# Weight conversion in half-size blocks, squares on POOL, and one more score group in flight: an 8-core macaron layer

## The chip, the cores and the metric

One Trainium2 chip, 8 cores, the same program on each. A core holds 1024 of the 8192 tokens and all weights, keys and values are read by every core. The metric is the device time of the slowest core, in microseconds (us).

## The reference, cut to what matters

```python
x = x + 0.5 * ffn(layernorm(x))     # 8 experts of rank 16, softmax router
x = x + attention(layernorm(x))     # 32 query heads, 8 K/V heads
x = x + 0.5 * ffn(layernorm(x))
# attention: q = rope(h @ Wq); K, V = kv_cache[block_table] (8192 keys)
#            softmax(q K^T / sqrt(128)) V, then @ Wo
# x: [2, 4096, 4096]; Wq, Wo: [4096, 4096]; all float32
```

There is no mask: each token attends to all 8192 keys of its head group.

## The kernel before

The layer is computed with features on the partitions: X is 32 tiles of 128 x 512 (feature tile x tokens), float32. The 1024 tokens of a core go through the whole layer in two chunks of 512, c = 0 and c = 1. One chunk is: LayerNorm and FFN, LayerNorm, query projection with rotation, attention, output projection, LayerNorm and FFN, store. There are thus six LayerNorms.

Five instruction streams are written out by hand. `Stream.add` appends an operation with its waits and its semaphore; an engine executes its own list strictly in order, so what stands behind a waiting instruction waits as well. POOL's list (`GP`) holds vector operations and the issue of every DMA that casts float32 to bfloat16.

- **LayerNorm** (`emit_LN`, from line 192). For each of 32 tiles: a cast of X to XN (line 200), a square of XN into SQr (line 207), and two matmuls with a matrix of ones, one that sums XN (line 215) and one that sums SQr (line 223). SQr is one buffer: the next square waits until the matmul has read it. Casts and squares alternate between POOL and DVE, the cast of a tile on the one and its square on the other. Then the tiles are normalised, even ones on POOL, odd ones on DVE (lines 262 and 266).
- **Projections** (line 428 for queries, 621 for the output). 32 output tiles of 32 matmuls each. The weights of a tile are two halves of WB, 128 x 2048 bfloat16 each; a half is loaded again as soon as its 16 matmuls are through, and is needed 16 matmuls later. In c = 0 the query projection loads Wq itself with a casting DMA from POOL (line 412). The output projection of both chunks (line 606) and the query projection of c = 1 (line 401) load copies in bfloat16, `wob` and `wqb`, which lie in the chip's memory.
- **Conversion** (`precast_pump`, line 454). These copies are made in c = 0, in 128 blocks, first the 64 of Wo, then the 64 of Wq. POOL issues a casting DMA from the weights into PCB (line 464), SP one from PCB to the copy (line 470). There is one PCB, so the next DMA on POOL waits for the write-back of the last. The pump is called at every 11th flush of a group in the attention stage of c = 0, and what is left of the queue is issued behind that stage. All `wob` blocks must have landed before the output projection's first load.
- **Attention** (`emit_ATT`, from line 499). 8 head groups, each of 4 query heads over 32 groups of 256 keys: 1024 groups in a chunk. A group is two score matmuls (line 517) into psA or psB in turn, one exponential of 128 x 1024 on ACT (line 524) into a slot of PS4, and, in `flush_group`, two row-sum matmuls (line 545) and two context matmuls (line 557). A group is flushed when more than two are pending; the pending ones are flushed at the end of each head group.
- **Keys and values** are four slabs of 2048 keys each in KT and VT. When the last query head of a head group has used a slab, POOL issues the loads of this slab for the next head group (lines 478 and 485), behind whatever stands in its list before.

```python
                if flushctr[0] % 11 == 0:
                    precast_pump(1)
...
            emit_ATT(c, po_qt)
            while pc_queue:
                precast_pump(1)
            emit_WO(c)
            dv_xn = emit_LN(c)
```

Of the kernel before, what the change touches and what calls it, by code (L numbers as in the profile page):

```python
# [8 lines left out]
BF16 = mybir.dt.bfloat16  # L9
# [12 lines left out]
NKEY = 8192  # L22
SLAB = 16
NSLAB = NK // SLAB
NPS = 6
ISQ = 1.0 / math.sqrt(128.0)
SHIFT = 12.0
EPS = 1e-5
# [45 lines left out]
def build_program():  # L74
# [13 lines left out]
    ropc_d = nc.dram_tensor("ropc", [128, TOK], F32, kind="ExternalInput").ap()  # L88
    rops_d = nc.dram_tensor("rops", [128, TOK], F32, kind="ExternalInput").ap()
    y_d = nc.dram_tensor("y", [D, TOK], F32, kind="ExternalOutput").ap()  # L90
    wqb_d = nc.dram_tensor("wqb", [2 * DT, 128, 2048], BF16).ap()
    wob_d = nc.dram_tensor("wob", [2 * DT, 128, 2048], BF16).ap()

    sPE, sPS, sAC, sDV, sPO = (Sem(n) for n in
        ("sPE", "sPS", "sAC", "sDV", "sPO"))
# [14 lines left out]
    with ctx:  # L110
        def sb(name, shape, dt):
            return ctx.enter_context(nc.sbuf_tensor(name, shape, dt))
# [24 lines left out]
        UR = sb("UR", [128, CH], F32)  # L137
        PS4 = sb("PS4", [128, NPS * CH], BF16)
        E8 = sb("E8", [8, CH], BF16)
        PCB = sb("PCB", [128, 2048], BF16)  # L140
        psA = ctx.enter_context(nc.psum_tensor("psA", [128, 1024], F32))
        psB = ctx.enter_context(nc.psum_tensor("psB", [128, 1024], F32))
        pc0 = ctx.enter_context(nc.psum_tensor("pc0", [128, 512], F32))
# [48 lines left out]
        def emit_LN(c):  # L192
# [1 line left out]
            cast_v = {}  # L194
            s2_v = {}
            for i in range(DT):
                ce = DV if (i % 2) else GP
                cs = sDV if (i % 2) else sPO
                cast_v[i] = ce.add(
                    (lambda i=i: lambda e: e.tensor_copy(tile(XN, i), tile(X, i)))(),  # L200
                    waits=[x_state[c][i], free.get(("xn", i))], inc=cs)
                cast_w = (cs, cast_v[i])
                free[("xrd", i)] = cast_w
                sqe = GP if (i % 2) else DV
                sqs = sPO if (i % 2) else sDV
                po_sq_v = sqe.add(
                    (lambda i=i: lambda g: g.tensor_tensor(  # L207
                        SQr[:, :], tile(XN, i), tile(XN, i), ALU.mult))(),
                    waits=[cast_w, free.get(("sq",))], inc=sqs)
                po_sq = (sqs, po_sq_v)  # L210
                w1 = [cast_w]
                if i == 0:
                    w1 += [bw(4), (sDV, dv_const)]
                pe_s1 = PE.add(
                    (lambda i=i: lambda t: t.matmul(  # L215
                        BNK[4], ONES[:, :], tile(XN, i),
                        start=(i == 0), stop=(i == DT - 1)))(),
                    waits=w1, inc=sPE)
                w2 = [po_sq]
                if i == 0:  # L220
                    w2 += [bw(5)]
                pe_s2 = PE.add(
                    (lambda i=i: lambda t: t.matmul(  # L223
                        BNK[5], ONES[:, :], SQr[:, :],
                        start=(i == 0), stop=(i == DT - 1)))(),
                    waits=w2, inc=sPE)
                s2_v[i] = pe_s2
                free[("sq",)] = (sPE, pe_s2)
# [135 lines left out]
        def emit_QT(c, dv_xn, cb_pre):  # L364
# [28 lines left out]
            for i in range(DT):  # L393
                if i == 0 and cb_pre is not None:
                    dghalf = cb_pre
                elif c > 0:
                    dghalf = []
                    for hh in range(2):
                        wsem = sWS0 if hh == 0 else sWS1
                        dg_cb = AC.add(  # L400
                            (lambda i=i, hh=hh: lambda sc: sc.dma_start(
                                WB[:, hh * 2048:(hh + 1) * 2048],
                                wqb_d[2 * i + hh]))(),
                            waits=[free.get(("wb", hh)), pco_done.get("q")],
                            inc=wsem, inc_amt=16)
                        dghalf.append((wsem, dg_cb))
                else:
                    dghalf = []
                    for hh in range(2):
                        wsem = sWB0 if hh == 0 else sWB1  # L410
                        dg_cb = GP.add(
                            (lambda i=i, hh=hh: lambda g: g.dma_start(
                                WB[:, hh * 2048:(hh + 1) * 2048]
                                .rearrange("p (j m) -> p j m", j=16),
                                wq_d.rearrange("(j p) m -> p j m", p=128)
                                [:, hh * 16:(hh + 1) * 16, i * 128:(i + 1) * 128]))(),
                            waits=[free.get(("wb", hh))], inc=wsem, inc_amt=16)
                        dghalf.append((wsem, dg_cb))
# [35 lines left out]
        def precast_pump(n=1):  # L454
            for _ in range(n):
                if not pc_queue:
                    return
                which, blk = pc_queue.pop(0)
                i, hh = blk // 2, blk % 2
                w_d = wo_d if which == "o" else wq_d  # L460
                dst_d = wob_d if which == "o" else wqb_d
                osem = sPCOo if which == "o" else sPCOq
                GP.add(
                    (lambda i=i, hh=hh, w_d=w_d: lambda g: g.dma_start(  # L464
                        PCB[:, :].rearrange("p (j m) -> p j m", j=16),
                        w_d.rearrange("(j p) m -> p j m", p=128)
                        [:, hh * 16:(hh + 1) * 16, i * 128:(i + 1) * 128]))(),
                    waits=[free.get(("pcb",))], inc=sPCI, inc_amt=16)
                v = SY.add(
                    (lambda blk=blk, dst_d=dst_d: lambda s: s.dma_start(  # L470
                        dst_d[blk], PCB[:, :]))(),
                    waits=[(sPCI, sPCI.val)], inc=osem, inc_amt=16)
                free[("pcb",)] = (osem, v)
                pco_done[which] = (osem, v)
# [24 lines left out]
        def emit_ATT(c, po_qt):  # L499
# [32 lines left out]
            def flush_group(item):  # L532
# [6 lines left out]
                for t in range(2):  # L539
# [22 lines left out]
                    if qh == 3 and t == 1 and (j % SLAB) == SLAB - 1:  # L562
                        free[("kvslab", j // SLAB)] = (sPE, pe_ctx)
                        if g + 1 < NG:
                            emit_kv_slab(c, g + 1, j // SLAB, ktv, vtv)
                if flushctr[0] % 11 == 0:
                    precast_pump(1)
                flushctr[0] += 1
                if grp == NK // 2 - 1:
# [17 lines left out]
            for g in range(NG):  # L587
                for qh in range(4):
                    for grp in range(NK // 2):
                        gg, ac_e = emit_scores_group(g, qh, grp)  # L590
                        pending.append((g, qh, grp, gg, ac_e))
                        if len(pending) > 2:
                            flush_group(pending.pop(0))
                while pending:
                    flush_group(pending.pop(0))
            free[("ps4", 0)] = (sPE, sPE.val)

        def emit_WO(c):
            ctx_all = (sDV, dv_ctx[NH - 1])
            pe_last = None  # L600
            for i in range(DT):
                dghalf = []
                for hh in range(2):
                    wsem = sWS0 if hh == 0 else sWS1
                    dg_cb = AC.add(
                        (lambda i=i, hh=hh: lambda sc: sc.dma_start(
                            WB[:, hh * 2048:(hh + 1) * 2048],
                            wob_d[2 * i + hh]))(),
                        waits=[free.get(("wb", hh)), pco_done.get("o")],
                        inc=wsem, inc_amt=16)  # L610
                    dghalf.append((wsem, dg_cb))
# [48 lines left out]
        for c in range(NCH):  # L660
# [18 lines left out]
            dv_xn = emit_LN(c)  # L679
            po_qt = emit_QT(c, dv_xn, cb_pre)  # L680
            if c == 0:
                pc_queue.extend([("o", b) for b in range(2 * DT)])
                pc_queue.extend([("q", b) for b in range(2 * DT)])
            emit_ATT(c, po_qt)
            while pc_queue:
                precast_pump(1)
# [95 lines left out]
```

How the kernel before makes its waits and increments, by code:

```python
    def replay(self, eng):  # L63
        for fn, waits, inc, amt in self.ops:
            for s, v in waits:
                eng.wait_ge(s.h, v)
            if fn is None:
                continue
            instr = fn(eng)
            if inc is not None:
                instr.then_inc(inc.h, amt)
```

## Time and profile before

| what | us |
|---|---|
| median of two timed runs | 5425.07 (5410.85 and 5439.28) |
| profiled execution, its own time | 4872.05 |
| its span on the slowest core (7) | 4870.5 |
| spans of the eight cores | 4819.3 to 4870.5 |

The profiled execution took 4872.05 us, 1.6 us more than its span, and 553 us less than the median of the timed runs. All durations in the rows below come from this one execution, and the stretches named there are counted from its start: attention of c = 0 from 717 to 2068 us, its output projection and the rest of the conversion to 2493, attention of c = 1 from 3135 to 4486. The granted clock of TensorE is given as a share of full speed (1.00 is 2.4 GHz, 0.50 is 1.2 GHz). PE is TensorE, PEld its weight loads, POOL GpSimd, SP SyncE.

### The profile page before, as it was taken

The page shows a single profiled execution, that of the slowest core. Times are in us where ns is not written, and L with a number is a line of the kernel's source. Part 1 is how long each engine was busy: PE and PEld are TensorE (multiplying, and loading weights), DVE is VectorE, ACT ScalarE, POOL GpSimd, SP SyncE. Part 2 cuts the span into 40 slices and gives each one's busy share as a digit, 9 for nine tenths or more (in the row PEclk, how much of TensorE's full clock was granted, in tenths as well). Part 3 has the DMA queues.
Part 4 walks back from the last instruction along what each step waited for, and adds up shares of the span by engine and source line. Part 5 has one row for each costly group of instructions (what it writes and reads, how often), then busy time and mean ns, then how long its engine had stood idle before and what let it go on. Part 6 is the DMA issues. An engine that isn't in the chain of part 4 may idle for free.

```text
span 4870.5 us, 46581 instructions; the slowest of 8 cores (4819.3 to 4870.5 us)
## 1 busy us (share of the span) xinstructions
PE 4116.2 (85%) x17224; PEld 1707.1 (35%) x17224; DVE 655.3 (13%) x937; ACT 2345.0 (48%) x2193; POOL 717.6 (15%) x722
## 2 busy tenths in 40 slices
PE   3667779999999999976734559999999999999995
PEld 0122224444444444422200114444444444444331
DVE  2531110000000000000014543200000000000015
ACT  0000018888888888800000000288888888887000
POOL 4431110111111111000033550000000000000004
PEclk9667779999999999988955559999999999999995
DMA  4168885866776676677834134202220221120432
GB/s 83 18 61 78 77 91 83 118 85 94 111 96 90 95 110 96 103 162 157 173 52 151 18 62 144 98 11 25 35 35 1 35 35 18 17 35 22 135 120 78
DMA packets 616055, 378.54 MB, mean 78 GB/s; under 512 B 549024, under 2 KB 549024, under 8 KB 615840
## 3 DMA queue, kind: packets, MB, share of 16 engines
q0 software_dynamic: 551392, 174.22, 35.2%
q10 hardware_dynamic: 27360, 99.63, 6.3%
q1 hardware_dynamic: 37088, 101.73, 5.6%
q8 instruction: 147, 2.41, 0.2%
q14 instruction: 68, 0.56, 0.0%
HBM read 465.83 MB, written 83.89 MB: 113 GB/s over the span
## 4 chain that ended last, share of the span: by engine, by line
PE 65%; DMA 19%; POOL 7%; issue 4%; ACT 3%; SPq 1%; DVE 1%; POOLq 0%; ACTq 0%; DVEq 0%
PE pc L557 16%; PE pl L545 16%; DMA PCB<-wq 8%; PE psA L517 8%; PE psB L517 8%; PE psA L428 8%; DMA WB<-wq 4%; PE psA L621 4%; DMA wqb<-PCB 4%; POOL XN L266 2%; PE pl L223 2%; POOL TTr L262 2%; POOL SQr L207 2%; ACT PS L524 2%; PE pl L215 1%
## 5 line engine op out<-in xcount | busy, mean ns | idle before, releaser
L524 ACT ACTIVATE PS<-psA,CST 128x1024 bf16<-128x1024 f32 x1024 | 1139.6, 1113 | 934.1 <-PE psA L517 934.1
L557 PE MATMUL pc<-PS,VT 128*128 128x512 bf16 x4096 | 1553.6, 379 | 1.3 <-DMA VT<-vt 1.3
L545 PE MATMUL pl<-PS,ONES 128*128 128x512 bf16 x4096 | 1553.8, 379 | 0.0
L524 ACT ACTIVATE PS<-psB,CST 128x1024 bf16<-128x1024 f32 x1024 | 1140.4, 1114 | 178.4 <-PE psB L517 170.9
L428 PE MATMUL psA<-XN,WB 128*128 128x512 bf16 x2048 | 562.8, 439 | 200.3 <-DMA WB<-wq 126.9
L517 PE MATMUL psA<-QC,KT 128*128 128x512 bf16 x2048 | 610.0, 379 | 30.9 <-ACT PS L524 30.6
L517 PE MATMUL psB<-QC,KT 128*128 128x512 bf16 x2048 | 610.0, 379 | 5.2 <-DVE UR L382 5.2
L621 PE MATMUL psA<-QC,WB 128*128 128x512 bf16 x2048 | 501.5, 407 | 130.2 <-DMA WB<-wob 124.0
L557 PEld LDWEIGHTS pc<-PS,VT 128*128 128x128 bf16 x4096 | 401.0, 98 | 486.1 <-issue 3.6
L545 PEld LDWEIGHTS pl<-PS,ONES 128*128 128x128 bf16 x4096 | 400.9, 98 | 484.5 <-issue 2.0
L244 ACT ACTIVATE G<-RSD,CST 128x512 f32<-128x512 f32 x6 | 4.3, 721 | 1079.4 <-DVE RSD L238 1079.4
L428 PEld LDWEIGHTS psA<-XN,WB 128*128 128x128 bf16 x2048 | 218.3, 109 | 541.4 <-issue 376.3
L580 DVE TENSOR_TENSOR QC<-pc,RSD 128x512 bf16<-128x512 f32 x64 | 44.3, 692 | 2656.7 <-ACT RSD L575 2656.7
L621 PEld LDWEIGHTS psA<-QC,WB 128*128 128x128 bf16 x2048 | 206.1, 103 | 425.6 <-issue 240.1
L517 PEld LDWEIGHTS psA<-QC,KT 128*128 128x128 bf16 x2048 | 196.3, 98 | 286.9 <-issue 60.8
L517 PEld LDWEIGHTS psB<-QC,KT 128*128 128x128 bf16 x2048 | 200.4, 98 | 247.6 <-issue 6.9
L478 POOL DMA_DIRECT2D KT<-kt x64 | 35.9, 561 | 1681.6 <-PE pc L557 1681.6
L215 PE MATMUL pl<-XN,ONES 128*128 128x512 bf16 x192 | 116.4, 606 | 143.8 <-POOL XN L200 143.8
L223 PE MATMUL pl<-SQr,ONES 128*128 128x512 bf16 x192 | 112.1, 584 | 100.3 <-POOL SQr L207 87.7
L464 POOL DMA_DIRECT2D PCB<-wq x64 | 73.1, 1143 | 689.4 <-DMA wqb<-PCB 679.8
L464 POOL DMA_DIRECT2D PCB<-wo x64 | 73.3, 1145 | 613.7 <-DMA wob<-PCB 613.7
L288 PE MATMUL pc<-XN,WRT 128*8 128x512 bf16 x128 | 64.8, 609 | 115.8 <-POOL XN L266 115.8
(59 smaller groups left out, 1478.2 us busy)
## 6 DMA issues: line engine op xcount, KB each, us to landing
WB<-wob ACTq DMA_DIRECT2D x128, 512.0 KB, 4.3
WB<-wq POOLq DMA_DIRECT2D x66, 512.0 KB, 6.7
KT<-kt POOLq DMA_DIRECT2D x64, 512.0 KB, 6.9
VT<-vt POOLq DMA_DIRECT2D x64, 512.0 KB, 9.3
PCB<-wo POOLq DMA_DIRECT2D x64, 512.0 KB, 7.2
wob<-PCB SPq DMA_DIRECT2D x64, 512.0 KB, 2.8
PCB<-wq POOLq DMA_DIRECT2D x64, 512.0 KB, 8.0
wqb<-PCB SPq DMA_DIRECT2D x64, 512.0 KB, 3.0
```

The costliest lines, as they stand in the source:

```text
L207: (lambda i=i: lambda g: g.tensor_tensor(SQr[:, :], tile(XN, i), tile(XN, i), ALU.mult))(),
L215: (lambda i=i: lambda t: t.matmul(BNK[4], ONES[:, :], tile(XN, i), start=(i == 0), stop=(i == DT - 1)))(),
L223: (lambda i=i: lambda t: t.matmul(BNK[5], ONES[:, :], SQr[:, :], start=(i == 0), stop=(i == DT - 1)))(),
L262: (lambda i=i, sl=sl: lambda e: e.tensor_tensor(tile(TTr, sl), tile(XN, i), MBB[:, :], ALU.subtract))(),
L266: (lambda i=i, sl=sl: lambda e: e.tensor_tensor(tile(XN, i), tile(TTr, sl), RSDB[:, :], ALU.mult))(),
L428: (lambda i=i, j=j, b=b: lambda t: t.matmul(BNK[b], WB[:, (0 if j < 16 else 2048) + (j % 16) * 128: (0 if j < 16 else 2048) + (j % 16) * 1 ...
L464: (lambda i=i, hh=hh, w_d=w_d: lambda g: g.dma_start(PCB[:, :].rearrange("p (j m) -> p j m", j=16), w_d.rearrange("(j p) m -> p j m", p=12 ...
L517: (lambda j=j, b=lo + t, h=h: lambda tt: tt.matmul(BNK[b], KT[:, j * 128:(j + 1) * 128], tile(QC, h), start=True, stop=True))(),
L524: (lambda slot=slot, big=big: lambda sc: sc.activation(PS4[:, slot * CH:(slot + 2) * CH], big[:, :], AF.Exp, bias=CST[:, 0:1], scale=ISQ))(),
L545: (lambda lb=lb, slot=slot, t=t, j=j: lambda tt: tt.matmul(BNK[lb], ONES[:, :], PS4[:, (slot + t) * CH:(slot + t + 1) * CH], start=(j == 0 ...
L557: (lambda g=g, j=j, slot=slot, t=t, cb=cb: lambda tt: tt.matmul(BNK[cb], VT[:, j * 128:(j + 1) * 128], PS4[:, (slot + t) * CH:(slot + t + ...
L621: (lambda i=i, j=j, b=b: lambda t: t.matmul(BNK[b], WB[:, (0 if j < 16 else 2048) + (j % 16) * 128: (0 if j < 16 else 2048) + (j % 16) * 1 ...
```

## The change

- The bfloat16 copies are made of 256 blocks of 128 x 1024 instead of 128 of 128 x 2048, and PCB has half the size. A block is 1024 runs of 512 bytes read and 256 KB written. It is still the only PCB.
- The pump is called at every 5th flush instead of every 11th: 205 times in the attention stage (94 before), with 51 half blocks left behind it (34 full blocks before).
- A load of half of WB from a copy takes two blocks: 256 rows of 2 KB instead of 128 rows of 4 KB.
- A group is flushed when more than three are pending instead of two; PS4 has four slots of 1024 instead of three.
- In LayerNorm all casts are on DVE and all squares on POOL.

```diff
-NPS = 6
+NPS = 8
...
-    wqb_d = nc.dram_tensor("wqb", [2 * DT, 128, 2048], BF16).ap()
-    wob_d = nc.dram_tensor("wob", [2 * DT, 128, 2048], BF16).ap()
+    wqb_d = nc.dram_tensor("wqb", [4 * DT, 128, 1024], BF16).ap()
+    wob_d = nc.dram_tensor("wob", [4 * DT, 128, 1024], BF16).ap()
...
-        PCB = sb("PCB", [128, 2048], BF16)
+        PCB = sb("PCB", [128, 1024], BF16)
...
             for i in range(DT):
-                ce = DV if (i % 2) else GP
-                cs = sDV if (i % 2) else sPO
-                cast_v[i] = ce.add(
-                    (lambda i=i: lambda e: e.tensor_copy(tile(XN, i), tile(X, i)))(),
-                    waits=[x_state[c][i], free.get(("xn", i))], inc=cs)
-                cast_w = (cs, cast_v[i])
-                free[("xrd", i)] = cast_w
-                sqe = GP if (i % 2) else DV
-                sqs = sPO if (i % 2) else sDV
-                po_sq_v = sqe.add(
+                cast_v[i] = DV.add(
+                    (lambda i=i: lambda v: v.tensor_copy(tile(XN, i), tile(X, i)))(),
+                    waits=[x_state[c][i], free.get(("xn", i))], inc=sDV)
+                free[("xrd", i)] = (sDV, cast_v[i])
+                po_sq = GP.add(
                     (lambda i=i: lambda g: g.tensor_tensor(
                         SQr[:, :], tile(XN, i), tile(XN, i), ALU.mult))(),
-                    waits=[cast_w, free.get(("sq",))], inc=sqs)
-                po_sq = (sqs, po_sq_v)
-                w1 = [cast_w]
+                    waits=[(sDV, cast_v[i]), free.get(("sq",))], inc=sPO)
+                w1 = [(sDV, cast_v[i])]
...
                                 WB[:, hh * 2048:(hh + 1) * 2048]
-                                wqb_d[2 * i + hh]))(),
+                                .rearrange("p (q e) -> p q e", q=2),
+                                wqb_d[4 * i + 2 * hh:4 * i + 2 * hh + 2]
+                                .rearrange("q p e -> p q e")))(),
...
-                i, hh = blk // 2, blk % 2
+                i, qq = blk // 4, blk % 4
...
-                        PCB[:, :].rearrange("p (j m) -> p j m", j=16),
+                        PCB[:, :].rearrange("p (j m) -> p j m", j=8),
                         w_d.rearrange("(j p) m -> p j m", p=128)
-                        [:, hh * 16:(hh + 1) * 16, i * 128:(i + 1) * 128]))(),
+                        [:, qq * 8:(qq + 1) * 8, i * 128:(i + 1) * 128]))(),
...
-                if flushctr[0] % 11 == 0:
+                if flushctr[0] % 5 == 0:
                     precast_pump(1)
...
-                        if len(pending) > 2:
+                        if len(pending) > 3:
                             flush_group(pending.pop(0))
...
-                pc_queue.extend([("o", b) for b in range(2 * DT)])
-                pc_queue.extend([("q", b) for b in range(2 * DT)])
+                pc_queue.extend([("o", b) for b in range(4 * DT)])
+                pc_queue.extend([("q", b) for b in range(4 * DT)])
```

The loads of `wob` at line 606 are changed in the same way as those of `wqb`.

The first place is POOL's queue in the first attention stage (c = 0), from the first conversion transfer after the four K/V slabs of group 0 on. PCB is the conversion buffer, KT and VT the slabs of the next head group; each row is one instruction or "xN" of them in a row. In the kernel before it reads:

```order
L464 DMA PCB<-wo 128x16x128
L464 DMA PCB<-wo 128x16x128 [waits sPCOo] x9
L478 DMA KT<-kt 128x2048 [waits sPE]
L485 DMA VT<-vt 128x16x128
L464 DMA PCB<-wo 128x16x128 [waits sPCOo]
L478 DMA KT<-kt 128x2048 [waits sPE]
L485 DMA VT<-vt 128x16x128
L478 DMA KT<-kt 128x2048 [waits sPE]
L485 DMA VT<-vt 128x16x128
L464 DMA PCB<-wo 128x16x128 [waits sPCOo]
L478 DMA KT<-kt 128x2048 [waits sPE]
```

and in the changed kernel:

```order
L460 DMA PCB<-wo 128x8x128
L460 DMA PCB<-wo 128x8x128 [waits sPCOo] x20
L474 DMA KT<-kt 128x2048 [waits sPE]
L481 DMA VT<-vt 128x16x128
L460 DMA PCB<-wo 128x8x128 [waits sPCOo] x2
L474 DMA KT<-kt 128x2048 [waits sPE]
L481 DMA VT<-vt 128x16x128
L460 DMA PCB<-wo 128x8x128 [waits sPCOo]
L474 DMA KT<-kt 128x2048 [waits sPE]
L481 DMA VT<-vt 128x16x128
L460 DMA PCB<-wo 128x8x128 [waits sPCOo] x2
```

Between two refills of the slabs POOL now has 20 or 21 block transfers to issue where there were 9 or 10, each waiting for the write-back of the block in front of it; the K/V loads of the next group stand behind all of them, in the same order as before.

The second place is the end of the same queue, the last slab refills of c = 0 and what stands between them and the LayerNorm behind the output projection. Before:

```order
L464 DMA PCB<-wq 128x16x128 [waits sPCOq]
L478 DMA KT<-kt 128x2048 [waits sPE]
L485 DMA VT<-vt 128x16x128
L464 DMA PCB<-wq 128x16x128 [waits sPCOq] x46
L200 CAST XN<-X 128x512 [waits sDV]
L207 TENSOR_TENSOR SQr<-XN 128x512 [waits sDV,sPE]
L200 CAST XN<-X 128x512
L207 TENSOR_TENSOR SQr<-XN 128x512 [waits sDV,sPE]
```

and in the changed kernel:

```order
L460 DMA PCB<-wq 128x8x128 [waits sPCOq]
L474 DMA KT<-kt 128x2048 [waits sPE]
L481 DMA VT<-vt 128x16x128
L460 DMA PCB<-wq 128x8x128 [waits sPCOq] x77
L202 TENSOR_TENSOR SQr<-XN 128x512 [waits sDV]
L202 TENSOR_TENSOR SQr<-XN 128x512 [waits sDV,sPE] x31
```

The LayerNorm's first POOL instruction stands behind 77 transfers of half size instead of behind 46 of full size, and POOL has the squares of all 32 tiles in a row where it alternated casts and squares.

The third place is the start of the first attention stage on PE (psA and psB hold scores, pl the row sums, pc the context). Before:

```order
L517 MATMUL psB<-QC,KT 128x512 [waits sDV]
L517 MATMUL psB<-QC,KT 128x512
L517 MATMUL psA<-QC,KT 128x512 [waits sAC]
L517 MATMUL psA<-QC,KT 128x512
L545 MATMUL pl<-PS,ONES 128x512
L557 MATMUL pc<-PS,VT 128x512 [waits sVT0]
L545 MATMUL pl<-PS,ONES 128x512
L557 MATMUL pc<-PS,VT 128x512
L517 MATMUL psB<-QC,KT 128x512 [waits sAC]
```

and in the changed kernel:

```order
L513 MATMUL psB<-QC,KT 128x512 [waits sDV]
L513 MATMUL psB<-QC,KT 128x512
L513 MATMUL psA<-QC,KT 128x512 [waits sAC]
L513 MATMUL psA<-QC,KT 128x512
L513 MATMUL psB<-QC,KT 128x512 [waits sAC]
L513 MATMUL psB<-QC,KT 128x512
L541 MATMUL pl<-PS,ONES 128x512
L553 MATMUL pc<-PS,VT 128x512 [waits sVT0]
L541 MATMUL pl<-PS,ONES 128x512
L553 MATMUL pc<-PS,VT 128x512
L513 MATMUL psA<-QC,KT 128x512 [waits sAC]
```

One more pair of score matmuls (psB, waiting for ACT) stands ahead of the first row-sum matmul; this recurs at the start of each of the eight head groups.


## Rows read from the trace of the kernel before

**Rows 1.** The page of the slowest core (7): busy time, share of the span and instructions.
```profile
PE 4116.2 (85%) x17224; PEld 1707.1 (35%) x17224; DVE 655.3 (13%) x937; ACT 2345.0 (48%) x2193; POOL 717.6 (15%) x722
```
**Rows 2.** Busy time of each engine by stretch: start:end, us, engines, granted clock, DMA share, GB/s.
```profile
717.00:2068.00 1351.00, 1331.15 (x6139) 598.49 (x6138) 22.13 (x32) 1161.65 (x1085) 156.34 (x151) 1.00 0.70 98
2068.00:2485.00 417.00, 264.47 (x1017) 106.08 (x1015) 22.14 (x32) 0.00 (x0) 35.38 (x31) 0.83 0.77 154
3135.00:4486.00 1351.00, 1332.25 (x6142) 599.14 (x6142) 22.81 (x33) 1165.99 (x1087) 47.69 (x56) 1.00 0.18 23
```
**Rows 3.** PE's waits from 2068 to 2500 us: total us, times, longest.
```profile
PE psA L621 <- DMA WB<-wob: 105.3, 34, 6.3
PE pl L215 <- POOL XN L200: 55.3, 1, 55.3
```
**Rows 4.** Timeline of POOL: start us, us, what [idle before it <- releaser].
```profile
735.70 1.15 POOL L464 DMA_DIRECT2D PCB<-wo  x1 [41.45 <-DMA wob<-PCB]
...
757.75 1.14 POOL L464 DMA_DIRECT2D PCB<-wo  x1 [9.30 <-DMA wob<-PCB]
768.32 1.14 POOL L464 DMA_DIRECT2D PCB<-wo  x1 [9.43 <-DMA wob<-PCB]
...
1041.61 1.14 POOL L464 DMA_DIRECT2D PCB<-wo  x1 [9.53 <-DMA wob<-PCB]
1042.74 0.56 POOL L478 DMA_DIRECT2D KT<-kt  x1
...
1062.05 1.16 POOL L464 DMA_DIRECT2D PCB<-wo  x1 [17.60 <-DMA wob<-PCB]
...
1078.00 1.15 POOL L464 DMA_DIRECT2D PCB<-wo  x1 [13.08 <-DMA wob<-PCB]
...
1912.90 1.15 POOL L464 DMA_DIRECT2D PCB<-wq  x1 [12.44 <-DMA wqb<-PCB]
...
2055.64 1.15 POOL L464 DMA_DIRECT2D PCB<-wq  x1 [9.53 <-DMA wqb<-PCB]
2069.76 1.14 POOL L464 DMA_DIRECT2D PCB<-wq  x1 [12.97 <-DMA wqb<-PCB]
...
2492.52 1.15 POOL L464 DMA_DIRECT2D PCB<-wq  x1 [9.70 <-DMA wqb<-PCB]
2493.66 0.62 POOL L200 CAST XN<-X 128x512 bf16<-128x512 f32 x1
```
**Rows 5.** Stretches of one conversion (POOL's busy time, granted clock, DMA share, GB/s written).
```profile
759.50:762.00 2.50, 0.00 (x0) 1.00 1.13 103
762.00:763.50 1.50, 0.00 (x0) 1.00 1.69 167
763.50:765.50 2.00, 0.00 (x0) 1.00 0.09 9
765.50:767.50 2.00, 0.00 (x0) 1.00 0.65 262
```
**Rows 6.** DMA issues by line: count, KB each, median us from issue to landing.
```profile
PCB<-wo POOLq DMA_DIRECT2D x64, 512.0 KB, 7.2
wob<-PCB SPq DMA_DIRECT2D x64, 512.0 KB, 2.8
...
WB<-wqb ACTq DMA_DIRECT2D x62, 512.0 KB, 3.3
```
**Rows 7.** Line 643, the last 32 stores of y (256 KB each).
```profile
DMA to landing us min/median/max: 2.3/3.0/3.1
```
**Rows 8.** Timeline of PE in the first LayerNorm, the sum-of-squares matmuls.
```profile
48.23 0.58 PE L223 MATMUL pl<-SQr,ONES 128*128 128x512 bf16 x1
...
50.14 0.59 PE L223 MATMUL pl<-SQr,ONES 128*128 128x512 bf16 x1 [0.91 <-POOL SQr L207]
...
51.40 0.58 PE L223 MATMUL pl<-SQr,ONES 128*128 128x512 bf16 x1
```
**Rows 9.** PE's waits in the second attention stage (3135 to 4486 us).
```profile
PE psA L517 <- ACT PS L524: 15.3, 30, 1.9
```

More of the change, by code:

```diff
@@ L218, in emit_LN @@
                     waits=w1, inc=sPE)
-                w2 = [po_sq]
+                w2 = [(sPO, po_sq)]
                 if i == 0:
@@ L401, in emit_QT @@
                             (lambda i=i, hh=hh: lambda sc: sc.dma_start(
-                                WB[:, hh * 2048:(hh + 1) * 2048],
-                                wqb_d[2 * i + hh]))(),
+                                WB[:, hh * 2048:(hh + 1) * 2048]
+                                .rearrange("p (q e) -> p q e", q=2),
+                                wqb_d[4 * i + 2 * hh:4 * i + 2 * hh + 2]
+                                .rearrange("q p e -> p q e")))(),
                             waits=[free.get(("wb", hh)), pco_done.get("q")],
@@ L463, in precast_pump @@
                 GP.add(
-                    (lambda i=i, hh=hh, w_d=w_d: lambda g: g.dma_start(
-                        PCB[:, :].rearrange("p (j m) -> p j m", j=16),
+                    (lambda i=i, qq=qq, w_d=w_d: lambda g: g.dma_start(
+                        PCB[:, :].rearrange("p (j m) -> p j m", j=8),
                         w_d.rearrange("(j p) m -> p j m", p=128)
-                        [:, hh * 16:(hh + 1) * 16, i * 128:(i + 1) * 128]))(),
+                        [:, qq * 8:(qq + 1) * 8, i * 128:(i + 1) * 128]))(),
                     waits=[free.get(("pcb",))], inc=sPCI, inc_amt=16)
@@ L606, in emit_WO @@
                         (lambda i=i, hh=hh: lambda sc: sc.dma_start(
-                            WB[:, hh * 2048:(hh + 1) * 2048],
-                            wob_d[2 * i + hh]))(),
+                            WB[:, hh * 2048:(hh + 1) * 2048]
+                            .rearrange("p (q e) -> p q e", q=2),
+                            wob_d[4 * i + 2 * hh:4 * i + 2 * hh + 2]
+                            .rearrange("q p e -> p q e")))(),
                         waits=[free.get(("wb", hh)), pco_done.get("o")],
```

## The prediction

> **What bounds the kernel now.** I read the page's busy line first: PE works 4116.2 us, 85% of the span, ACT 48%, POOL 15% [rows 1]. By that alone only PE's time would count. The busy time by stretch says where it does not. In both attention stages PE is busy 1331 to 1332 of 1351 us at a granted clock of 1.00, the upper of its two levels, 2.4 GHz; that is 1351/1024 = 1.32 us for a group of 256 keys [rows 2]. Between 2068 and 2485 us PE is busy only 264.47 of 417 us and the clock is 0.83 [rows 2]. PE's waits of that stretch name two causes: 105.3 us for halves of WB, in 34 waits, and one wait of 55.3 us for POOL's first cast of the LayerNorm behind the output projection [rows 3]. POOL's timeline shows why POOL came late: its last conversion transfer starts at 2492.52 and the cast follows at 2493.66 [rows 4]. From 1912.90 to the end POOL does nothing but issue a block, wait for its write-back, and issue the next.
>
> So there are two clocks in chunk 0: PE's, which sets the attention stage, and the conversion chain of POOL and SP, which sets the end of the output projection. The chain is one block at a time: with one PCB nothing of it overlaps. A block takes 768.32 - 757.75 = 10.57 us where nothing else loads the DMA queues, and (2055.64 - 1912.90)/13 = 10.98 on a longer average [rows 4]; I take 10.6. It is made of 7.2 us from issue to landing for the load, 2.8 for the write-back, and some 0.3 at each handover [rows 6].
>
> **The size of a block.** The change turns 128 blocks into 256 halves, so the question is what a half costs. The stretches inside one block, issued at 757.75, show it. From 759.5 to 762.0 the queues write at 103 GB/s, which is 258 KB, half the block; from 762.0 to 763.5 at 167 GB/s, which is 251 KB, the other half; until 765.5 only 9 GB/s; then the write-back [rows 5]. A half load thus saves the second stretch, 1.5 us, perhaps 0.1 more in the tail. The issue takes 1.14 us for 2048 runs and 0.56 for the 128 rows of a KT slab [rows 4], so about 0.85 for 1024 runs: 0.3 saved. The write-back now has the size of a store of y, 256 KB, whose landing takes 2.3 at least and 3.0 in the middle of a train [rows 7], against 2.8 for 512 KB [rows 6]; I take 2.4, 0.4 saved. The half block costs 10.6 - 1.6 - 0.3 - 0.4 = 8.3 us. The bounds are 5.3 (strictly proportional) and 10.6 (nothing saved). 8.3 stands nearest to the rows inside the block.
>
> The Trainium skill has a rule that speaks against this change too: in "DMA: Bandwidth & Descriptors", section "Anatomy of one DMA — SWDGE (gpsimd) path", a DMA costs about 2.0 us fixed plus its bytes over 436 GB/s. The rows agree that much of a block is fixed: of 10.6 us the two stretches of the load take 4.0. As an estimate from that page, 0.5 MB less read saves 1.2 us and 0.25 MB less written 0.6, so a half would cost 8.8, and the chain below would end 127 us later than mine.
>
> **The conversion chain, part by part.** The second transfer starts at 735.70 [rows 4], since the first lands behind the slabs of group 0; I leave that. From it to the last issue there are 254 half blocks: 254 x 8.3 = 2108 us. Slab refills share the queues. Two blocks with two slabs beside them took 1078.00 - 1041.61 = 36.4 us instead of 21.2, so 7.6 a slab [rows 4]; I take 7, for 28 slabs 196 us, bounds 0 and 8. Beside the output projection a block took (2492.52 - 2069.76)/31 = 13.6 us instead of 11.0, so its 62 or so loads of WB cost the chain 31 x 2.65 = 82 us [rows 4]; the same loads come again. Sum: 735.7 + 2108 + 196 + 82 = 3122 against 2492.5 now. The LayerNorm moves by +629 us.
>
> Would POOL, before that, wait for PE as it does now? Between two sets of refills there are 25.6 pumps for 1351/8 = 169 us of PE work. The chain needs 25.6 x 8.3 + 4 x 7 = 240 us. So it is the chain that never waits and PE that does: the K/V loads of the next head group stand in POOL's list behind 20 or 21 blocks, and PE will stop at the head of each group for KT. The last slab is issued after 178 further blocks, at about 735.7 + 178 x 8.3 + 196 = 2409 us; 104 groups remain, so attention ends near 2560 instead of 2068. The output projection then takes at most the 370 us it has now (from 2068 to 2438, which is POOL's cast at 2493.66 less the wait of 55.3) and ends at 2930, still ahead of 3122. PE's waits in attention, its 105.3 us for WB and its clock in that stretch are therefore covered by the chain, and cost nothing on top.
>
> **LayerNorm.** The sums of squares are chained through the one SQr. Start to start, the step through POOL's square takes 50.14 - 48.23 = 1.91 us and that through DVE's 51.40 - 50.14 = 1.26 [rows 8]. With all squares on POOL every step is 1.91: 16 x 0.65 = 10.4 us a LayerNorm, for six of them about +61 (rounded to 10.2, as the first step has no predecessor). The two of them ahead of attention shift the chain's start, so all six count. DVE's casts run ahead and are covered by POOL; were POOL slowed by them it would be some us more. Bounds 0 and +90.
>
> **Three pending groups.** In steady state a score matmul waits for the exponential two groups back either way, and that covers what the flush needs. In attention of c = 1 all waits for ACT are 15.3 us in 30 [rows 9], and PE is full, so there is nothing to win beyond those. At the start of a head group one more pair of scores has to wait for ACT: about 1.1 (ACT's group) less 0.4 (a pair of matmuls) = 0.7 us, eight times: +5 us. In c = 0 it is covered. Bounds -15 and +10.
>
> **WB in rows of 2 KB.** A half lands in 3.3 us [rows 6] and is needed some 3.5 us after its issue, so there is hardly slack. Twice the rows for the same bytes: I take 0.1 us for some 62 loads in each of two stages of c = 1, nearly all hidden today: +10 us. Bounds 0 and 124 (1 us each).
>
> **The sum.** On the profiled execution: 4872 + 629 + 61 + 5 + 10 = 5577 us. The median of the timed runs is 5425, 553 above that execution, and no row shows where the 553 us lie. If all of it lay outside what the chain covers, the answer would be 5425 + 705 = 6130. I place it by PE's busy time, the likeliest carrier: 1331 of 4116 us lie in attention of c = 0 and 264 beside the conversion [rows 1, 2], and there 553 x 1595/4116 = 214 us would be hidden by the longer chain. That gives 5425 + 705 - 214 = 5916 us, 9% slower.
>
> **Rivals.** First, the one on the other side: *the half block costs half*. For it: the block's data does split into equal halves [rows 5]. Against it: of the 7.2 us to landing the two halves take only 4.0, the rest is in every block, and of the write-back the smallest landing is 2.3 us for half the bytes [rows 5 to 7]. At 5.3 us a set needs 25.6 x 5.3 + 28 = 164 us, less than PE's 169: attention stays as it is, 51 halves are left, 51 x 5.3 + 82 = 352 us, and the LayerNorm starts near 2425, 68 us earlier, about when the output projection ends. With +76 from the other edits this is 4880 on the profile, 5433 against the median: within 2%. The point from which it decides is a half block of about 6.0 us; below it the kernel is not slower by 2%. To be 2% faster the LayerNorm would have to start 184 us earlier, which the output projection forbids (it ends at 2438).
>
> Second, *a half saves next to nothing* (10.0 us): the slow first stretch is the preparation of the runs and the write-back stays at 2.8. For it: the 103 GB/s against 167 [rows 5], and the 3.0 us in the middle of the stores [rows 7]. The chain ends at 3554 and the time is 5916 + 432 = 6348.
>
> Third, *WB in 2 KB rows is late every time*: 1 us for each of 124 loads, 5916 + 114 = 6030.
>
> **How the numbers follow.** My forecast has 0.70; half costs half 0.12 (0.09 within 2%, 0.03 for a better end than worked out); hardly anything saved 0.09; WB late 0.05; something else that slows 0.04. Faster by over 2%, about what a measurement of this kernel can tell from no change: 0.03; within 2%: 0.09; slower: 0.88. A half block between 7.3 and 9.3 us gives 5916 -254 and +254; where the 553 us lie adds from -339 (5577) to +214. The range is 5500 to 6170.
>
> **What would show it.** Right: in chunk 0 PE waits for KT at the head of each group after the first, some 60 to 70 us a group in all; about 240 us between sets of refills; POOL's blocks 8.3 us apart; the LayerNorm of the output projection begins near 3120 us with POOL's square as releaser; steps of 1.91 us in all six LayerNorms; attention of c = 1 still near 1351 us. Wrong: blocks closer than 6 us; attention of c = 0 at 1351 us; or a LayerNorm that starts at the end of the output projection.

## The result, and the profile after

The changed kernel is slower: ratio to the kernel before 1.0934, 95% interval 1.0882 to 1.0985. In some executions of either kernel the cores of one or both dies had a lower clock (to judge by their times, also in the two timed runs that the prediction started from), so the ratio is of the others alone, 5305 to 5354 us against 4858 to 4876, and the profile below, in which cores 0 to 3 were so slowed, is read on core 7, span 5286.9 us (before 4870.5).

By stretch, the columns as in [rows 2]: attention of c = 0, its output projection, what follows until the LayerNorm, attention of c = 1.

```profile
717.00:2349.00 1632.00, 1384.23 (x6163) 608.21 (x6164) 26.71 (x39) 1166.61 (x1088) 222.52 (x256) 0.92 0.60 85
2349.00:2640.00 291.00, 239.06 (x1024) 99.94 (x1023) 22.48 (x34) 0.00 (x0) 26.51 (x31) 0.96 0.76 167
2640.00:2840.00 200.00, 1.53 (x4) 0.46 (x5) 10.75 (x31) 0.00 (x0) 29.96 (x30) 0.51 0.48 72
3526.00:4886.00 1360.00, 1338.84 (x6132) 599.34 (x6133) 24.13 (x35) 1165.44 (x1086) 47.70 (x56) 0.99 0.18 22
```

The first stage was 1351 us with PE 1331 busy [rows 2]; now PE is idle for 248 us of it. Then PE does nothing for 200 us. PE's waits name who was late, first from 717 to 2349 us, then from 2349 to 2900:

```profile
PE psA L513 <- DMA KT<-kt: 218.1, 20, 22.7
```

```profile
PE pl L217 <- POOL SQr L202: 225.5, 32, 197.4
PE psA L619 <- DMA WB<-wob: 53.9, 32, 5.4
```

KT was waited for not once in the first stage before. The one wait of 197.4 us is the old wait for POOL's first cast, 55.3 us in [rows 3]: the first square on POOL stands behind the last block. The waits for `wob`, 105.3 before, have halved: beside half blocks these loads land after 4.5 us in this stretch (median), beside full ones after 5.9. POOL's timeline (as [rows 4]): blocks in a row, slab loads among them, and the end of the conversion.

```profile
2141.50 0.87 POOL L460 DMA_DIRECT2D PCB<-wq  x1 [6.11 <-DMA wqb<-PCB]
2148.80 0.87 POOL L460 DMA_DIRECT2D PCB<-wq  x1 [6.43 <-DMA wqb<-PCB]
2149.67 0.56 POOL L474 DMA_DIRECT2D KT<-kt  x1
2150.21 1.17 POOL L481 DMA_DIRECT2D VT<-vt  x1
2163.30 0.88 POOL L460 DMA_DIRECT2D PCB<-wq  x1 [11.92 <-DMA wqb<-PCB]
...
2835.74 0.87 POOL L460 DMA_DIRECT2D PCB<-wq  x1 [6.01 <-DMA wqb<-PCB]
2836.63 1.05 POOL L202 TENSOR_TENSOR SQr<-XN 128x512 bf16<-128x512 bf16 x1
2838.67 1.04 POOL L202 TENSOR_TENSOR SQr<-XN 128x512 bf16<-128x512 bf16 x1 [0.99 <-PE pl L217]
2840.58 1.04 POOL L202 TENSOR_TENSOR SQr<-XN 128x512 bf16<-128x512 bf16 x1 [0.88 <-PE pl L217]
```

The KT load at 2149.67 has no wait in front of it: PE had released the slab long before, and the load stood behind the blocks. In none of the 28 refills of c = 0 did POOL wait for PE (17 block intervals with such a wait before). A half block takes 7.3 us here. The LayerNorm starts at 2836.6 instead of 2493.7 us, and its squares come every 1.91 us. The DMA issues say what a half block is made of (columns as [rows 6]):

```profile
PCB<-wo POOLq DMA_DIRECT2D x128, 256.0 KB, 4.5
wob<-PCB SPq DMA_DIRECT2D x128, 256.0 KB, 2.0
```

against 7.2 and 2.8 for a full one [rows 6].

Of the 416 us between the spans of core 7, 343 lie ahead of the LayerNorm behind the output projection (22 of them from the first two LayerNorms), some 48 in the other four LayerNorms, 15 in the query projection of c = 1 and 12 in its attention. The last output projection takes 247.7 us on core 7 and 248.7 before, but there core 7 was an exception: the other seven cores took 238 to 243 before, and cores 4 to 6 take 246 to 251 now.

### The profile page after: what moved, and what is told of

Same layout as the page of the kernel before. It is cut to its first block, busy times and chain, and to the rows that moved or that the text cites. A ratio compares the mean times of both kernels' runs of the same rounds, so it can differ in the third digit from the quotient of the medians.

```text
span 5585.1 us, 47155 instructions; the slowest of 8 cores (5286.9 to 5585.1 us)
## 1 busy us (share of the span) xinstructions
PE 4513.4 (81%) x17224; PEld 1803.5 (32%) x17224; DVE 679.9 (12%) x937; ACT 2350.8 (42%) x2193; POOL 857.9 (15%) x850
## 4 chain that ended last, share of the span: by engine, by line
PE 44%; DMA 40%; POOL 8%; issue 5%; SPq 1%; DVE 1%; ACT 1%; POOLq 0%; DVEq 0%; ACTq 0%
DMA PCB<-wo 12%; DMA PCB<-wq 11%; PE pl L541 9%; PE pc L553 9%; PE psA L424 8%; DMA wob<-PCB 6%; DMA wqb<-PCB 6%; PE psB L513 5%; PE psA L513 5%; PE psA L619 5%; DMA WB<-wq 4%; POOL SQr L202 4%; POOL XN L260 2%; PE pl L217 2%; POOL TTr L256 2%
## 5 line engine op out<-in xcount | busy, mean ns | idle before, releaser
L541 PE MATMUL pl<-PS,ONES 128*128 128x512 bf16 x4096 | 1687.3, 412 | 0.0
L553 PE MATMUL pc<-PS,VT 128*128 128x512 bf16 x4096 | 1685.6, 412 | 0.3 <-DMA VT<-vt 0.3
L513 PE MATMUL psA<-QC,KT 128*128 128x512 bf16 x2048 | 676.9, 415 | 245.6 <-DMA KT<-kt 231.0
L513 PE MATMUL psB<-QC,KT 128*128 128x512 bf16 x2048 | 675.2, 414 | 13.1 <-ACT PS L520 8.0
L541 PEld LDWEIGHTS pl<-PS,ONES 128*128 128x128 bf16 x4096 | 427.0, 104 | 569.9 <-issue 340.6
L553 PEld LDWEIGHTS pc<-PS,VT 128*128 128x128 bf16 x4096 | 426.8, 104 | 569.9 <-issue 339.8
L619 PE MATMUL psA<-QC,WB 128*128 128x512 bf16 x2048 | 545.3, 436 | 35.0 <-DMA WB<-wob 33.4
L202 POOL TENSOR_TENSOR SQr<-XN 128x512 bf16<-128x512 bf16 x192 | 208.3, 1085 | 747.5 <-DVE XN L198 584.3
L460 POOL DMA_DIRECT2D PCB<-wq x128 | 119.4, 933 | 915.5 <-DMA wqb<-PCB 887.1
L460 POOL DMA_DIRECT2D PCB<-wo x128 | 112.1, 875 | 924.6 <-DMA wob<-PCB 883.2
```

Of the source, the lines that this page charges most:

```text
L202: (lambda i=i: lambda g: g.tensor_tensor(SQr[:, :], tile(XN, i), tile(XN, i), ALU.mult))(),
L460: (lambda i=i, qq=qq, w_d=w_d: lambda g: g.dma_start(PCB[:, :].rearrange("p (j m) -> p j m", j=8), w_d.rearrange("(j p) m -> p j m", p=128 ...
L513: (lambda j=j, b=lo + t, h=h: lambda tt: tt.matmul(BNK[b], KT[:, j * 128:(j + 1) * 128], tile(QC, h), start=True, stop=True))(),
L541: (lambda lb=lb, slot=slot, t=t, j=j: lambda tt: tt.matmul(BNK[lb], ONES[:, :], PS4[:, (slot + t) * CH:(slot + t + 1) * CH], start=(j == 0 ...
L553: (lambda g=g, j=j, slot=slot, t=t, cb=cb: lambda tt: tt.matmul(BNK[cb], VT[:, j * 128:(j + 1) * 128], PS4[:, (slot + t) * CH:(slot + t + ...
L619: (lambda i=i, j=j, b=b: lambda t: t.matmul(BNK[b], WB[:, (0 if j < 16 else 2048) + (j % 16) * 128: (0 if j < 16 else 2048) + (j % 16) * 1 ...
```

## The experiments

Ratios are to the kernel before, measured beside each.

**1. Half blocks alone: half_pump5.** The kernel before with

```diff
-        PCB = sb("PCB", [128, 2048], BF16)
+        PCB = sb("PCB", [128, 1024], BF16)
...
-                if flushctr[0] % 11 == 0:
+                if flushctr[0] % 5 == 0:
```

and the blocks and WB loads of the change that go with it.

> The kernel before with half-size blocks, pump at every 5th flush; casts and squares, PS4 and the pending groups as before. Theory A (the chain of blocks through the one PCB is longer because a half block costs about 7.2 us, 67% of a full one): the LayerNorm behind the output projection begins near 2820 us on a core whose clock is undisturbed (2493 before, 2836 in the changed kernel), ratio to before about 1.07. Rival B (LayerNorm and the other edits carry most of the 9%): ratio 1.03 or less.

Ratio 1.0715 (1.0689 to 1.0741). The last block is issued at 2813.1 us on core 7, and PE waits in attention of c = 0 for the same thing, longest 24.8 us:

```profile
PE psA L519 <- DMA KT<-kt: 239.0, 20, 24.8
```

So block size and pump carry 7 of the 9%; B falls. (The rows of 2 KB are in this run too; experiment 4 prices them.)

**2. Casts on DVE, squares on POOL: ln_only.** The change of `emit_LN` alone.

> The kernel before with all casts on DVE and all squares on POOL, nothing else. Theory A: six LayerNorms of about 10 to 12 us more each, +61 to +70 us, ratio 1.013 to 1.014. Rival B: the casts on DVE disturb POOL's squares through the whole LayerNorm, +100 us or more, ratio over 1.02. Rival C: one LayerNorm hides behind the conversion tail, +50 us, 1.010.

No ratio with an interval came of it; its fastest run was 4932.92 against 4853.12, 1.016, from one run only, and core 7's trace has the six steps: the first LayerNorm's statistics are ready at 109.8 us instead of 98.3, and from the first to the last matmul that sums squares the six take 365 us together instead of 298. That is +67 us, 11 each, and theory A; B would have been +100. The extra over 10 us comes while DVE's casts still run beside the squares (the first 17 us), as the changed kernel's fourth LayerNorm shows:

```profile
3013.58 1.03 POOL L202 TENSOR_TENSOR SQr<-XN 128x512 bf16<-128x512 bf16 x1 [70.66 <-DVE XN L198]
3015.49 1.31 POOL L202 TENSOR_TENSOR SQr<-XN 128x512 bf16<-128x512 bf16 x1 [0.88 <-PE pl L217]
...
3030.78 1.04 POOL L202 TENSOR_TENSOR SQr<-XN 128x512 bf16<-128x512 bf16 x1 [0.88 <-PE pl L217]
```

Seven squares take 1.31 instead of 1.04 us, then the casts are done and all others take 1.04. In the LayerNorm behind the output projection, where DVE had finished the casts long before POOL's first square, no square takes over 1.05 us, and the chain is 9.8 us longer than before, not 11 to 12.

**3. The reverse: ln_rev.**

```diff
-                ce = DV if (i % 2) else GP
+                ce = GP
...
-                sqe = GP if (i % 2) else DV
+                sqe = DV
```

> The kernel before with the casts all on POOL and the squares all on DVE, the reverse of the change. Theory A (each LayerNorm is a chain of square, sum matmul, next square; a step through DVE takes 1.26 us, through POOL 1.91): 16 x 0.65 = 10 us less in each of six, ratio 0.986 to 0.988. Rival: what costs in ln_only is the squares and casts no longer being shared out, in whatever direction: slower than before, ratio 1.01.

Ratio 0.9886 (0.9855 to 0.9916): theory A, and the six LayerNorms' sums of squares take 232 us together instead of 298. What counts is which engine squares, because the square is in the chain and the cast is not; that the work is shared out evenly does not count.

**4. Rows of 4 KB for WB: after_wide.** The half block goes into one half of a 4 KB row:

```diff
-                        dst_d[blk], PCB[:, :]))(),
+                        dst_d[blk // 2][:, (blk % 2) * 1024:(blk % 2 + 1) * 1024],
+                        PCB[:, :]))(),
```

> The changed kernel, but the half blocks are written into rows of 4 KB of the copy, so that WB is loaded in rows of 4 KB as before. Theory A (2 KB rows cost little): 10 to 25 us faster than the changed kernel, ratio to before 1.088 to 1.091. Rival: the 2 KB rows cost 1 us a load: about 120 us faster, ratio 1.07.

No ratio with an interval came of it; its two lowest runs, 5292.19 and 5294.14 us, are 1.090 of the 4855.99 beside them. The traces decide: on core 7 the first and last matmul of the query projection of c = 1 lie 290.4 us apart, in the changed kernel 301.5; in the output projection 236.7 and 247.7. On core 5 it is 285.4 and 296.2, 239.3 and 249.5. That is 21 to 22 us in c = 1. It may be too much: in after_pend2 below, which also has 2 KB rows, the medians of the eight cores are 293 and 248 us, here 287 and 239, which makes 16. A half of WB lands after 3.2 to 3.3 us with 4 KB rows, and 3.6 to 3.8 in the changed kernel. So 2 KB rows cost 16 to 22 us in c = 1, within theory A, and far from 120.

**5. Two pending groups: after_pend2.** `len(pending) > 3` back to `> 2`.

> The changed kernel with two pending groups instead of three. Theory A: 5 to 10 us faster in attention of the second chunk, nothing in the first, ratio to before 1.091 to 1.093. Rival: the third pending group helps PE over waits and its removal costs 10 us or more, ratio 1.096.

Ratio 1.0882 (1.0851 to 1.0914). This interval overlaps that of the changed kernel, so the ratios alone do not price the third pending group; the stage does. Attention of c = 1 takes 1347.9 us from its first to its last exponential instead of 1359.2, 11 us less, slightly more than I expected. Every other run agrees: on cores 5 and 7 the stage takes 1359 to 1362 us with three pending and 1346 to 1349 with two. The waits for ACT account for only a third of it: 18.8 us in that stage with three pending, 15.4 with two. The granted clock at the start of some head groups has most of the rest. Stretches of 5 us there, with three pending, then with two (start:end, us, PE busy, granted clock, DMA share, GB/s):

```profile
3695.00:3700.00 5.00, 3.91 (x19) 1.00 0.92 91
3700.00:3705.00 5.00, 4.08 (x11) 0.66 0.75 112
```

```profile
3666.50:3671.50 5.00, 3.97 (x19) 1.00 0.71 69
3671.50:3676.50 5.00, 4.43 (x21) 1.00 1.13 149
```

Here, behind two waits close together, 1.59 and 0.41 us, the granted clock fell, and the matmuls behind them start 0.43 us apart instead of 0.22, at the lower of the two levels:

```profile
3700.50 0.59 PE L513 MATMUL psA<-QC,KT 128*128 128x512 bf16 x2 [1.59 <-ACT PS L520]
3701.51 0.92 PE L513 MATMUL psB<-QC,KT 128*128 128x512 bf16 x2 [0.41 <-ACT PS L520]
3702.22 0.63 PE L541 MATMUL pl<-PS,ONES 128*128 128x512 bf16 x1
3702.65 0.63 PE L553 MATMUL pc<-PS,VT 128*128 128x512 bf16 x1
```

But the same two waits do not always bring it. On core 7 it came at four of the seven later head groups, on cores 4 to 6 at four, five and four of seven. At this one the clock stayed:

```profile
4383.59 0.59 PE L513 MATMUL psA<-QC,KT 128*128 128x512 bf16 x2 [1.59 <-ACT PS L520]
4384.59 0.59 PE L513 MATMUL psB<-QC,KT 128*128 128x512 bf16 x2 [0.41 <-ACT PS L520]
```

```profile
4383.00:4388.00 5.00, 4.00 (x18) 1.00 1.11 147
```

From one such start to the next a head group takes 168.5 us with two pending, 169.1 with three where the clock stayed, and some 170.8 where it fell: 0.6 us for the added wait, 1.7 more for the clock. With two pending it fell at none of the seven later starts on any of the eight cores.

**6. Half blocks, old pump rate: half_pump11.** half_pump5 with `% 11`.

> The kernel before with half-size blocks and the pump still at every 11th flush. Theory A (only the chain counts, and what of it lies beside PE's attention work): attention of the first chunk stays at about 1351 us, 162 half blocks are left behind it, and the LayerNorm begins near 1899 + 174 x 7.4 + 50 = 3240 us; ratio to before about 1.15. Rival D (the denser pump, which puts the K/V loads late, is what costs): better than half_pump5, ratio under 1.07.

Ratio 1.1529 (1.1501 to 1.1557). Attention of c = 0 is back at 1346.6 us, and the whole loss is at its end, where PE waits for the first cast and for the first `wob` (all of PE up to 3230 us):

```profile
PE pl L215 <- POOL XN L200: 690.8, 1, 690.8
PE psA L625 <- DMA WB<-wob: 233.9, 36, 184.7
```

The denser pump of the change is therefore no cost but a saving, 8% of the kernel before's time; D falls.

**7. Full blocks, new pump rate: full_pump5.** The kernel before with `% 5`.

> The kernel before with full blocks and the pump at every 5th flush. The whole conversion is then over after 5 of 8 head groups. Theory A in its first form (the length of the chain is all): 128 x 10.8 us is unchanged, the LayerNorm begins no later than before, ratio 1.00 or less. Theory A' (K/V loads stand in POOL's list behind the pumps, so PE is held back while the pump is denser than the chain can go): the slabs of group 5 come near 2240 us, 360 groups follow, the LayerNorm begins near 2975 us, ratio about 1.10.

Ratio 1.0972 (1.0935 to 1.1010): A' holds, A in its first form falls. The last block is issued at 2179 us, 314 earlier than before, and the kernel is 10% slower:

```profile
PE psA L517 <- DMA KT<-kt: 574.9, 18, 95.4
```

A pump that asks for more than the chain delivers holds back the K/V loads behind it in POOL's list. With 11 and full blocks the pumps of a head group fitted beside PE's 169 us (11.6 x 10.8 = 125 us and the slabs); with 5 neither size does through one PCB, the half block with 25.6 x 7.2 = 184 us and the slabs, the full one with 25.6 x 10.8 = 276.

**8. Two half-size buffers: half_two5, and after_two.** half_pump5, and the changed kernel, with PCB of full size again, used as two halves:

```diff
+                sl = blk % 2
+                sin = (sPCI, sPCI1)[sl]
...
-                        PCB[:, :].rearrange("p (j m) -> p j m", j=8),
+                        PCB[:, sl * 1024:(sl + 1) * 1024].rearrange("p (j m) -> p j m", j=8),
...
-                    waits=[free.get(("pcb",))], inc=sPCI, inc_amt=16)
+                    waits=[free.get(("pcb", sl))], inc=sin, inc_amt=16)
```

> half_pump5 with two half-size PCB in the space of the one full-size PCB, used in turn, each with semaphores of its own. Theory A (it is the single buffer that makes the fixed part of each transfer count): a half block every 4 to 4.5 us, attention of the first chunk back to about 1351 us, the LayerNorm begins at the end of the output projection near 2360 us, ratio 0.97 to 0.98. Rival E (the queues' bandwidth or the number of runs is the limit): still over 6 us a half block, ratio over 1.03.

> The changed kernel with two half-size PCB in turn, all else as in the changed kernel. Theory A (the chain through one PCB is 7 of the 9%, LayerNorm and small things the rest): half_two5 at 0.981 plus 0.015 for LayerNorm and 0.005 for the third pending group, ratio 0.998 to 1.005. Rival: something else of the change costs beside these, ratio over 1.01.

half_two5: 0.9814 (0.9792 to 0.9836). Two blocks are in flight, and a pair takes 8.3 to 8.5 us around the rows shown and 8.7 in the middle of all in the attention stage (median), 4.3 a half block; attention of c = 0 takes 1348.1 us, and the last waits for KT are gone. POOL's timeline:

```profile
922.56 0.87 POOL L471 DMA_DIRECT2D PCB<-wo  x1 [6.07 <-DMA wob<-PCB]
924.11 0.88 POOL L471 DMA_DIRECT2D PCB<-wo  x1 [0.68 <-DMA wob<-PCB]
930.91 0.87 POOL L471 DMA_DIRECT2D PCB<-wo  x1 [5.92 <-DMA wob<-PCB]
```

after_two: 1.0009 (0.9991 to 1.0026), within the expectation. The 1.95% between the two is the LayerNorm's (1.4%) and the third group's, which here costs 13 to 14 us in each chunk. The single buffer accounts for all of the loss that these and the 2 KB rows do not; E falls.

**9. What can be had: half_two4, best5, best_skew4.** half_two4 pumps at every 4th flush, so that nothing is left beside the output projection. best5 is half_two5 with the squares in the two halves of TTr (the first use of TTr in the normalising then waits for the last sum); best_skew4 is half_two4 with that, and each cast issued two tiles ahead of its square:

```diff
-                        SQr[:, :], tile(XN, i), tile(XN, i), ALU.mult))(),
+                        tile(TTr, i % 2), tile(XN, i), tile(XN, i), ALU.mult))(),
...
+            cast_tile(0)
+            cast_tile(1)
+            for i in range(DT):
+                if i + 2 < DT:
+                    cast_tile(i + 2)
```

> half_two5 with the pump at every 4th flush, so that all 256 half blocks are issued in the attention stage. Theory A: attention still bound by PE, nothing left beside the output projection, which ends 20 to 50 us earlier; ratio 0.970 to 0.978. Rival: the denser pump delays the K/V loads and PE waits for KT, ratio over 0.985.

> half_two5, and in LayerNorm two buffers for the squares (the two halves of TTr, idle at that time), casts and squares alternating as before. The chain through one square buffer was 1.6 us a tile; two tiles should take 1.7 us, limited by POOL: 20 to 25 us less in each of six LayerNorms, ratio to before about 0.945 to 0.955. If the chain through SQr is not what limits the first half of LayerNorm: as half_two5.

> half_two4 with two buffers for the squares and each cast issued two tiles ahead of its square. In best5 a pair of tiles still took 2.73 us, since DVE's next square waited for POOL's cast, that stood behind POOL's square. With the casts ahead POOL is the limit with 1.04 + 0.61 = 1.65 us a pair: 16 us less in each of six LayerNorms than in best5, ratio 0.945 to 0.955. Rival: the cast ahead of its square makes no difference, ratio as best5 with the gain of half_two4, 0.965.

half_two4: 0.9647 (0.9621 to 0.9673), better than expected; its output projection of c = 0 takes 247.3 us instead of 315.3. best5: 0.9731 (0.9708 to 0.9755), a miss: 7 us a LayerNorm instead of 20 to 25. Its timeline has the reason, POOL then DVE:

```profile
62.21 1.04 POOL L209 TENSOR_TENSOR TTr<-XN 128x512 bf16<-128x512 bf16 x1 [1.14 <-DVE XN L202]
63.20 0.61 POOL L202 CAST XN<-X 128x512 bf16<-128x512 f32 x1
...
63.98 0.43 DVE L209 TENSOR_TENSOR TTr<-XN 128x512 bf16<-128x512 bf16 x1 [1.97 <-PE pl L226]
64.32 0.42 DVE L202 CAST XN<-X 128x512 bf16<-128x512 f32 x1
```

Each engine's cast stands behind its square, so square, cast, square, cast is still one chain over both engines, 2.74 us a pair. (The profile puts DVE's wait down to PE, whose sum from that buffer was over at 62.41; what ended just before, at 63.81, is POOL's cast.) With the casts ahead, best_skew4 reaches 0.9432 (0.9382 to 0.9482), faster than both kernels. A pair takes 1.93 us there, not 1.65, and a LayerNorm 13 us less than in best5, not 16.

## Why the prediction was right, and where its working was not

**The mechanism held step by step.** The conversion chain sets chunk 0; POOL never waits for PE in it; PE waits for KT at each head group after the first; the LayerNorm begins behind the last block with POOL's square as releaser; the steps there are 1.91 us; attention of c = 1 is near 1351. The sizes that hang on the half block were too large: sets of refills come 202 to 211 us apart and not 240, and PE waits for KT 218 us in all, 31 for each of seven groups where I had said 60 to 70.

**The size of a half block was wrong.** "The half block costs 10.6 - 1.6 - 0.3 - 0.4 = 8.3 us" failed; the median without a slab beside it is 7.2 and the mean 7.4 us. The load lands after 4.5 us, 2.7 less than a full one, where I had 1.9 saved. In one half block, issued at 2105.79, the slow start is still there and the fast stretch is short, as taken:

```profile
2107.50:2108.00 0.50, 0.00 (x0) 1.00 0.52 42
2108.00:2108.50 0.50, 0.00 (x0) 1.00 1.00 93
2108.50:2109.00 0.50, 0.00 (x0) 1.00 1.78 175
2109.00:2109.50 0.50, 0.00 (x0) 1.00 1.68 167
2109.50:2110.00 0.50, 0.00 (x0) 1.00 0.56 71
```

The writing lasts 2.5 us instead of 4.0, the 1.5 us of the working. But the landing comes some 0.2 us behind it, where for the full block [rows 5] it came 1.4 us behind; this (my working took 0.1 us off the tail, and it lost 1.2) and the write-back (2.0 us, not 2.4) are what I missed. Why the tail shrinks no run here shows. The Trainium skill's rule ("DMA: Bandwidth & Descriptors", "Anatomy of one DMA — SWDGE (gpsimd) path"), which gave 8.8 us as an estimate, was further off: the load saved 2.7 us for 0.5 MB less read, where its 436 GB/s make 1.2.

**The chain's other terms.** On core 7, 169 plain intervals in attention took 1242 us, 28 with a slab 350 and 57 beside or after the output projection 486: from 757.4, where the second transfer starts, that is 2836. A slab cost 5.3 us, not 7. I had 3122; of the 286 us too much, some 240 are the half block's size.

**The small terms.** LayerNorm +61 expected, +70 measured (10 to 14 each); 67 of it is in the chain of squares, and what there goes beyond +61 is POOL beside DVE, which the working named and left out of the sum. The third group +5 expected, +12 measured: the added wait was right (0.6 us a head group for my 0.7) and the clock that fell behind some of these waits was not thought of. 2 KB rows +10 expected, +16 to +22 measured.

**The time.** By its own sum, 5577 on 4872, the prediction said a ratio of 1.145, outside the measured 1.088 to 1.099. The ratio of what I gave, 5916 on 5425, is 1.091, and the agreement is luck: "I place it by PE's busy time" took 214 us off, and the base of 5425 stands 553 above a time that the comparison puts at 4858 to 4876. The 553 us lay in the two timed runs, not in what the chain covers. What was taken off happened to offset most of the 240 us of the half block: 705 - 214 = 491 us more was forecast, some 455 came. The direction and the cause were right; the size came out right through an error that cancelled another.

**The rivals.** Half costs half: no, 68% of a full block, above the 6.0 us that I gave as the point of decision. Hardly anything saved: no. WB late every time: no, 16 to 22 us in c = 1 and not 124.

## What to carry to other kernels

Halving a transfer that goes through one buffer in turn (load, wait, write back, wait) does not halve its time: here 10.6 us became 7.2, and the work 36% longer. If the space is there for the full buffer, use it as two halves; the same halves then came every 4.3 us. Before a background stream is issued more often, compare its time for one period with the period of the main loop, and look at what stands behind it in the same engine's list: a pump that asks for too much turned harmless background work into a wait of PE for K and V. And when work is moved between engines, ask which of the operations is in a chain through one buffer: only that one's duration counts, not the balance.

## What the runs showed that I had not expected

A pair of waits of 1.59 and 0.41 us at the start of a head group was followed by a fall of PE's granted clock, to 0.66 over 5 us, with matmuls at the lower level, in 17 of 28 cases (cores 4 to 7 of the changed kernel); a wait of 1.60 us alone, with two pending, in none of 28. What decides between the cases no run here shows. Over the stage it made 12 us of an added wait that is worth some 4.

DVE and POOL slow each other in LayerNorm. In best_skew4, where both are never idle there, DVE's cast takes 1.26 instead of 0.42 us, its square 0.82 instead of 0.43, POOL's cast 0.80 instead of 0.61 and its square 1.21 instead of 1.04 (so in four of the six LayerNorms; in the other two DVE's cast takes 0.83 and its square 1.14):

```profile
61.05 1.26 DVE L202 CAST XN<-X 128x512 bf16<-128x512 f32 x1
61.97 0.80 POOL L202 CAST XN<-X 128x512 bf16<-128x512 f32 x1
62.23 0.82 DVE L214 TENSOR_TENSOR TTr<-XN 128x512 bf16<-128x512 bf16 x1
62.74 1.21 POOL L214 TENSOR_TENSOR TTr<-XN 128x512 bf16<-128x512 bf16 x1
```

The Trainium skill says in "GPSIMD Engine Reference", section "Specifications", that POOL's interfaces to SBUF are shared with the Vector engine. The trace agrees in that both engines' operations are longer side by side; that the interface is what they wait for is not shown. POOL's two operations now fill the pair, 1.21 + 0.80 us less the 0.04 by which each overlaps the next, and that is why a pair of tiles stayed at 1.93 us. How much of it each kind of operation causes was not tried.
